# A gated delta rule on one core: decay exponents spread as rows by DMA, queries left unnormalised, keys scaled in place

### What is the reference?

```python
def _l2norm(x, eps=1e-06):
    return x * jax.lax.rsqrt(jnp.sum(x * x, axis=-1, keepdims=True) + eps)

def _chunk_gated_delta_rule(q, k, v, g, beta):          # CHUNK = 64, DK = DV = 128
    q = _l2norm(q)
    k = _l2norm(k)
    q = q.transpose(0, 2, 1, 3) * DK ** (-0.5)
    ...
    v_beta = v * beta[..., None]
    k_beta = k * beta[..., None]
    g = jnp.cumsum(g, axis=-1)
    dg = g[..., :, None] - g[..., None, :]
    decay = jnp.tril(jnp.exp(jnp.tril(dg)))
    M = -jnp.tril(jnp.einsum('bhnik,bhnjk->bhnij', k_beta, k) * decay, k=-1)
    T = solve_triangular(eye - M, jnp.broadcast_to(eye, M.shape), lower=True)
    v_new = jnp.einsum('bhnij,bhnjd->bhnid', T, v_beta)
    k_cumdecay = jnp.einsum('bhnij,bhnjd->bhnid', T, k_beta * jnp.exp(g)[..., None])

    def step(state, inp):
        q_i, k_i, v_i, kcd_i, g_i, dm_i = inp
        attn = jnp.where(lower_incl, jnp.einsum('bhik,bhjk->bhij', q_i, k_i) * dm_i, 0.0)
        vn = v_i - jnp.einsum('bhik,bhkv->bhiv', kcd_i, state)
        inter = jnp.einsum('bhik,bhkv->bhiv', q_i * jnp.exp(g_i)[..., None], state)
        out = inter + jnp.einsum('bhij,bhjv->bhiv', attn, vn)
        ...
...
# B, S, H = 8, 512, 256; NK = 16 key heads, NV = 32 value heads, KCONV = 4
qkvz = (hidden_states @ W_qkvz).reshape(B, S, NK, 2 * DK + 2 * R * DV)
...
conv = sum((xp[:, j:j + S, :] * conv_weight[:, j] for j in range(KCONV)))
mixed = jax.nn.silu(conv)
...
core = _chunk_gated_delta_rule(q, k, v, g, beta)
x = core * jax.nn.silu(z.astype(jnp.float32))
x = x * jax.lax.rsqrt(jnp.mean(x * x, axis=-1, keepdims=True) + EPS) * norm_weight
return x.reshape(B, S, VD) @ W_out
...
x = _layernorm(x + attention(x)); x = _layernorm(x + ternary_ffn(x))
```

### What does the change do?

- Decay: the cumulated exponents of the columns' side stay float32, are turned once by TensorE and lie in DRAM; each step a DMA spreads 1024 of them over all 128 partitions (`grow`), GpSimd's affine select writes -1e30 over the masked half, and eight Exp instructions, one for each unit, add the other exponent as a bias (`gcol`) and write the decay. The mask product, the row products and their bank are gone.
- Queries: they aren't normalised. Their SiLU writes the buffer that the Gram and state products read; the sum of squares is added, scaled, to the epsilon of the output's norm.
- Keys: the inverse norms go to DRAM and come back spread over the partitions; VectorE multiplies the keys with them in their channel layout. ScalarE copies the turned keys for `kw`, and GpSimd puts the inverse norm into the factor of `kw`.
- No turns back, no copies of them. PSUM banks and `ORDER` are laid out anew.

```diff
             m["vec"] = sa("vec", [128, ITS, SMALL])
             m["cw"] = sa("cw", [128, NK, 4 * TAPS])
-            m["rows_dram"] = nc.dram_tensor("rows_scratch", (ITS, 2, 3, R, S), bf16, kind="Internal").ap()
+            m["rowv"] = sa("rowv", [128, ITS, NU])
+            m["rows_dram"] = nc.dram_tensor("rows_scratch", (ITS, NC, R, C), f32, kind="Internal").ap()
+            m["rk_dram"] = nc.dram_tensor("rk_scratch", (1, NC * C), f32, kind="Internal").ap()
             m["wout_dram"] = nc.dram_tensor("wout_scratch", (NK, 128, R, H), f32, kind="Internal").ap()
             gates(nc, io, m)
             delta_rule(nc, io, m)
...
         ba_mm, ba_out, x_ready, abs_ready, exp_a, exp_abs = (signal(f"g_{n}") for n in ("ba_mm", "ba_out", "x", "abs", "expa", "expabs"))
-        graw_ready, cum_mm, cum_out, dl_ready, parts_ready = (signal(f"g_{n}") for n in ("graw", "cum_mm", "cum_out", "dl", "parts"))
+        graw_ready, cum_mm, cum_out, dl_ready = (signal(f"g_{n}") for n in ("graw", "cum_mm", "cum_out", "dl"))
         turn_mm, turn_out, chain = signal("g_turn_mm"), signal("g_turn_out"), signal("g_chain")
         rows_out = [signal(f"g_rows_out{w}", 16) for w in range(2)]
         wout_ready, wout_out = signal("g_wout"), signal("g_wout_out", 16)
-        NTURN = 2 * NB // 4
         block = ctx.enter_context(nc.Block())
         loads = [
...
         def rows_to_dram(engine, w):
 
-            engine.wait_ge(turn_out.sem, (w + 1) * NTURN // 2)
-            dst = rows_dram.rearrange("(k b) w q h s -> w q k h b s", b=B)
-            for q in range(3):
-                for b in range(B):
-                    engine.dma_start(dst[w, q, :, :, b, :], rows[q * NV:(q + 1) * NV, w, b * S:(b + 1) * S])\
-                        .then_inc(rows_out[w].sem, 16)
+            engine.wait_ge(turn_out.sem, w + 1)
+            dst = rows_dram.rearrange("(k b) n h i -> b n k h i", b=B)
+            for b in range(w * B // 2, (w + 1) * B // 2):
+                for n in range(NC):
+                    engine.dma_start(dst[b, n], rows[n * NV:(n + 1) * NV, b, :]).then_inc(rows_out[w].sem, 16)
 
...
-            for g in range(NTURN):
-                w, n0 = g // (NTURN // 2), g % (NTURN // 2) * 4
-                pe.wait_ge(parts_ready.sem, w + 1)
-                if g >= 2:
-                    pe.wait_ge(turn_out.sem, g - 1)
-                for n in range(4):
-                    last = nc.tensor.transpose(pt[g % 2][0:3 * NV, n * C:(n + 1) * C],
-                                               parts[:, n0 + n, w, :, :].rearrange("p q h -> p (q h)"), identb[:, :])
+            for w in range(2):
+                pe.wait_ge(cum_out.sem, w + 1)
+                for i in range(B // 2):
+                    b = w * B // 2 + i
+                    last = nc.tensor.transpose(pt[w][:, i * C:(i + 1) * C], gs[:, b * NC:(b + 1) * NC, :].rearrange("p n h -> p (n h)"),
+                                               ident[:, :])
                 last.then_inc(turn_mm.sem, 1)
 
...
+            for w in range(2):
+                act.wait_ge(turn_mm.sem, w + 1)
+                nc.scalar.activation(rows[:, w * B // 2:(w + 1) * B // 2, :], pt[w][:, :].rearrange("p (b c) -> p b c", c=C),
                                      ACT.Copy).then_inc(turn_out.sem, 1)
...
-                link(nc.vector.tensor_copy(parts[:, :, w, 0, :], src[:, :, :]))
-                link(nc.vector.tensor_tensor(r1[:, :, :], src[:, :, :], parts[:, :, w, 0, :], ALU.subtract))
-                link(nc.vector.tensor_copy(parts[:, :, w, 1, :], r1[:, :, :]))
-                link(nc.vector.tensor_tensor(r1[:, :, :], r1[:, :, :], parts[:, :, w, 1, :], ALU.subtract))
-                nc.vector.tensor_copy(parts[:, :, w, 2, :], r1[:, :, :]).then_inc(parts_ready.sem, 1)
-                if w == 0:
-                    ve.wait_ge(parts_ready.sem, 1)
+            for b in range(B):
+                for h in range(R):
+                    o = rowv[:, :, :].rearrange("p (k b) (n h) -> p b h n k", b=B, n=NC)[:, b, h]
+                    i = hj[:, :, :].rearrange("p (b n) (k h) -> p b h n k", b=B, h=R)[:, b, h]
+                    nc.vector.tensor_copy(o, i)
             ve.wait_ge(more_in.sem, 16 * (len(loads) - FIRST))
             nc.vector.tensor_scalar(wout[:, :, :], wout[:, :, :], nwt[:, 0:1], None, ALU.mult).then_inc(wout_ready.sem, 1)
 
 
...
         expo_eps = sb("expo_eps", [128, 5, NC])
         wo = [sb(f"wo{p}", [128, R, H]) for p in range(2)]
         small = [sb(f"small{p}", [128, NC, KINDS, R]) for p in range(2)]
         cws = [sb(f"cws{p}", [128, 4 * TAPS]) for p in range(2)]
-        lrow = sb("lrow", [6, R, NC, C], bf16)
-        rrow = sb("rrow", [6, R, NC, C], bf16)
+        grow = sb("grow", [128, NU, C])
+        gcol = [sb(f"gcol{p}", [128, NU]) for p in range(2)]
         conv = [sb(f"conv{c}", [128, S]) for c in range(4)]
+        qsum = sb("qsum", [128, ITS, NC])
+        qeps = sb("qeps", [128, NC])
+        junk = sb("junk", [128, NU, D], bf16)
         ssq = sb("ssq", [128, 2, NC])
-        ssqe = sb("ssqe", [128, 2, NC])
-        rn = sb("rn", [128, 2, NC])
...
-        proj_bank, z_bank = (ps[6], ps[7], ps[6], ps[7]), (ps[6], ps[5])
-        turn_bank, back_bank = (ps[5], ps[6], ps[5], ps[7]), (ps[5], ps[6])
-        gram_bank, decay_bank = (ps[5], ps[7]), (ps[7], ps[7])
-        o_turn_bank, out_bank = (ps[6], ps[5]), (ps[5], ps[5])
-
+        proj_bank = (ps[7], ps[5], ps[5], ps[6])
+        z_bank = (ps[7], ps[7])
+        turn_bank = (ps[7], ps[5], ps[7], ps[6])
+        gram_bank = (ps[6], ps[7])
+        o_turn_bank = (ps[6], ps[7])
+        out_bank = (ps[7], ps[6])
 
...
         proj_mm, tap_first, tapped, silued, z_ready = signal("proj_mm", 4), signal("tap_first", 4), signal("tapped", 12), signal("silued", 4), signal("z_ready", 2)
         z_mm = signal("z_mm", 2)
 
-        turn_mm, squares, eps_in, rnorm, normed = signal("turn_mm", 4), signal("squares", 2), signal("eps_in", 2), signal("rnorm", 2), signal("normed", 2)
-        back_mm, kq_ready, vt_ready, kw_ready = signal("back_mm", 2), signal("kq_ready", 2), signal("vt_ready", 2), signal("kw_ready", 2)
-
-        gram_mm, decay_mm, decay_ready, attn_ready, sys_ready, sys_diag, sys_rounded = (
-            signal(n, 2) for n in ("gram_mm", "decay_mm", "decay_ready", "attn_ready", "sys_ready", "sys_diag", "sys_rounded"))
+        turn_mm, squares, eps_in, rnorm, keys_copied = signal("turn_mm", 4), signal("squares", 2), signal("eps_in"), signal("rnorm"), signal("keys_copied")
...
+            at(-2, ("x_copy", g1)) + at(0, ("u_first", g1)) + at(-1, ("ks_mm", 1)) + at(0, ("tap", V1), ("conv", V0, 1), ("t_first", g1),
+               ("t_first_copy", 1), ("t_first_copy", 0), ("project_z", g1)) + at(1, ("split", 1)) + at(0, ("z", g1)) + at(1, ("split", 2))
+            + at(0, ("conv", V1, 1)) + at(-1, ("residual", 1), ("out", 0)) + at(0, ("p_mm", 0)) + at(-1, ("y", 1)) + at(1, ("split", 3))
+            + at(-1, ("y_copy", 1), ("qs_mm", 1)) + at(0, ("rnorm", Q), ("p", 0), ("t_mm", 0)) + at(-1, ("update_mm", 1)) + at(0, ("u_mm", 0),
+               ("t_copy", 0), ("conv", V0, 2)) + at(-1, ("q_part", 1), ("state", 1)) + at(0, ("p_mm", 1), ("u_copy", 0), ("p", 1), ("conv", V1, 2))
+            + at(-1, ("intra_mm", 1), ("ks_mm", 2)) + at(0, ("t_mm", 1), ("u_mm", 1), ("conv", V0, 3), ("t_copy", 1)) + at(1, ("project", K))
+            + at(0, ("p_mm", 2), ("silu", V0), ("conv", V1, 3)) + at(1, ("project", Q)) + at(0, ("kw", 0)) + at(-1, ("out", 1))
+            + at(1, ("mask_row", g0)) + at(0, ("u_copy", 1)) + at(-1, ("qs_mm", 2)) + at(1, ("tap", K)) + at(0, ("p", 2)) + at(1, ("tap", Q))
+            + at(0, ("t_mm", 2)) + at(-1, ("residual", 2)) + at(0, ("u_mm", 2), ("low", g0)) + at(-1, ("y", 2)) + at(0, ("t_copy", 2))
+            + at(-2, ("out_mm", g1)) + at(-1, ("load_wout", 0)) + at(0, ("silu", V1)) + at(1, ("conv", K, 1), ("conv", Q, 1), ("conv", K, 2),
+               ("conv", Q, 2), ("conv", K, 3)) + at(-1, ("gate", g0)) + at(1, ("split", 4)) + at(2, ("load", 0)) + at(-1, ("y_copy", 2))
+            + at(0, ("p_mm", 3)) + at(-1, ("q_part", 2), ("intra_mm", 2)) + at(0, ("turn", V0), ("p", 3), ("u_copy", 2)) + at(-1, ("update_mm", 2))
+            + at(-2, ("added", g1)) + at(-1, ("o_square", g0), ("o_rnorm", g0)) + at(1, ("silu", K)) + at(-1, ("state", 2)) + at(0, ("t_mm", 3),
+               ("vt", 0), ("u_mm", 3), ("t_copy", 3), ("turn", V1), ("u_copy", 3)) + at(1, ("turn", K)) + at(0, ("p_mm", 4)) + at(1, ("squares", K))
+            + at(0, ("vt", 1)) + at(-1, ("out", 2), ("ks_mm", 3), ("qs_mm", 3)) + at(0, ("p", 4)) + at(-1, ("residual", 3)) + at(0, ("t_mm", 4),
+               ("t_copy", 4), ("u_mm", 4)) + at(-1, ("q_part", 3)) + at(1, ("rnorm", K), ("store_norm", 0), ("load_norm", 0))
+            + at(-1, ("o_norm", g0), ("y", 3), ("y_copy", 3)) + at(0, ("u_copy", 4), ("p_mm", 5)) + at(-1, ("o_turn", g0)) + at(0, ("p", 5))
```

(167 more changed lines are left out.)

111 lines of the change are left out of this document (43 added, 68 removed).

### Where does the old version spend its time?

The page is one execution under the profiler, slowest core; times in us unless marked ns, Lnnn a source line. Parts: engine busy times, 40 slices in busy tenths (PEclk is TensorE's granted clock), DMA queues, the critical chain, the costliest instruction groups (busy, mean ns, idle before and its releaser), DMA issues. The chain is left out here.

```text
span 4882.9 us, 140476 instructions
## 1 busy us (share of the span) xinstructions
PE 4634.1 (95%) x45578; PEld 3958.0 (81%) x45578; DVE 3673.0 (75%) x6752; ACT 3718.7 (76%) x10197; POOL 3057.6 (63%) x3690
## 2 busy tenths in 40 slices
PE   3599999999999999999999999999999999999587
PEld 3488888888888888888888888888888888888476
DVE  5477787777777787787778778787877878787454
ACT  1488888888888888888888888888888888888343
POOL 0466666666666666666666666666666666666143
PEclk9799999999999999999999999999999999999799
DMA  3211111111111111111111111111111111111000
GB/s 113 90 41 52 46 45 52 39 52 39 52 47 44 52 39 52 39 52 48 43 52 39 52 39 52 50 41 52 39 52 39 52 50 41 52 39 44 29 14 22
DMA packets 112100, 229.97 MB, mean 47 GB/s; under 512 B 9264, under 2 KB 24752, under 8 KB 112048
## 3 DMA queue, kind: packets, MB, share of 16 engines
q1 hardware_dynamic: 110896, 228.51, 14.4%
q10 hardware_dynamic: 1152, 0.79, 0.1%
HBM read 219.30 MB, written 9.96 MB: 47 GB/s over the span
## 5 line engine op out<-in xcount | busy, mean ns | idle before, releaser
L838 DVE SCALAR_TENSOR_TENSOR conv<-ps,cws,conv 128x511 f32<-128x511 f32 (+2 forms) x1536 | 1094.9, 741 | 73.5 <-ACT conv L731 73.5
L879 DVE CAST_PREDICATED pl<-masks,ps 128x512 f16<-128x512 uint16 x768 | 546.6, 712 | 535.5 <-PE ps L617 519.9
L529 PE MATMUL ps<-xb,wb 128*128 128x512 f32 x3072 | 843.3, 410 | 52.5 <-POOL xb L1008 49.0
L1014 POOL TENSOR_TENSOR xo<-xo,zs 128x512 f32<-128x512 f32 x256 | 327.4, 1279 | 891.3 <-DVE xo L930 891.3
L529 PEld LDWEIGHTS ps<-xb,wb 128*128 128x128 f32 x3072 | 543.7, 190 | 144.5 <-issue 48.3
L784 ACT ACTIVATE t<-ps 128x512 f16<-128x512 f32 x768 | 462.6, 602 | 171.0 <-PE ps L625 161.0
L731 ACT ACTIVATE conv<-ps,cws 128x512 f32<-128x512 f32 x512 | 349.9, 683 | 246.5 <-PE ps L529 240.0
L1008 POOL TENSOR_TENSOR wb<-wst,wb 128x512 fp32r<-128x512 f32 x384 | 491.8, 1281 | 30.9
L714 PE MATMUL ps<-wo,xt 128*128 128x256 f32 x2048 | 498.0, 386 | 3.4 <-ACT xt L817 2.6
L788 ACT ACTIVATE u<-ps 128x512 f16<-128x512 f32 x768 | 465.0, 605 | 0.0
L736 ACT ACTIVATE conv<-conv 128x512 f32<-128x512 f32 x512 | 322.4, 630 | 180.2 <-DVE conv L838 178.7
(11 more groups left out here) (161 smaller groups left out, 12201.0 us busy)
## 6 DMA issues: line engine op xcount, KB each, us to landing
wst<-in_Wqkvz SPq DMA_DIRECT2D x128, 768.0 KB, 4.8
xst<-in_xT SPq DMA_DIRECT2D x128, 512.0 KB, 5.5
wo<-wout_scratch SPq DMA_DIRECT2D x128, 256.0 KB, 5.4
gxb<-in_xT SPq DMA_DIRECT2D x8, 512.0 KB, 3.5
wout<-in_W_out SPq DMA_DIRECT2D x1, 4096.0 KB, 15.4
yacc<-in_x_tok SPq DMA_DIRECT2D x2, 2048.0 KB, 19.6
wout_scratch<-wout SPq DMA_DIRECT2D x1, 4096.0 KB, 12.5
out<-fob SPq DMA_DIRECT2D x8, 512.0 KB, 3.0
```

The lines of the kernel that those rows point to most:

```text
L529: last = nc.tensor.matmul(proj_bank[c][:, :], wb[:, pw, k * WCOL + c * D:k * WCOL + (c + 1) * D], xb[:, px, k * S:(k + 1) * S], start=(i = ...
L838: nc.vector.scalar_tensor_tensor(out=conv[c][:, back:S], in0=proj_bank[c][:, 0:S - back], scalar=cws[p][:, c * TAPS + 3 - back:c * TAPS + ...
L879: nc.vector.copy_predicated(halves(pl[l], l, 0), mask[:, None, :, :].broadcast_to([128, NU, C // (4 << l), 2 << l]), packed(p_bank, l)).th ...
```

### How long did it take before?

| what | value |
|---|---|
| time, median of 3 runs | 4886.9 us (4884.82 to 4887.08) |
| the profiled execution: time, span | 4884.65 us, 4882.9 us |
| busy over the span: PE, PEld, DVE, ACT, POOL | 95%, 81%, 75%, 76%, 63% |
| mean granted TensorE clock | 0.982 |
| one step of the main loop, L666 of chunk 0 to the next one | 34.17 us (from 1999.83 to 2034.00) |
| L569, PE, turning keys and queries back | x1024, 158.5 us busy |
| L592 and L597, PE, mask and rows of the decay | x256 and x1024, 98.6 and 100.5 us busy |
| L764, ACT, copies of the turned keys and queries out of PSUM | x256, 141.3 us busy, 622 ns each |
| L759, ACT, copy of turned values, 128x512 | x256, 151.8 us busy, 593 ns each |
| L752, ACT, squares with their accumulator reads | 268.9 and 212.5 us busy |
| L845, DVE, scaling by the inverse norms | x256, 176.0 us busy, 687 ns each |
| L988, POOL, affine select, 128x512 | x256, 163.3 us busy, 638 ns each |
| L973, POOL, the power -0.5 | x256, 257.9 us busy, 1007 ns each |
| wo<-wout_scratch, 256 KB, issue to landing | 5.4 us median |

### What was predicted before the run?

The prediction took TensorE to bound the main loop (busy 4187.67 of 4200 us). Its sum was 4887 - 293 (removed work) - 10 (gates' stage) + 64 (new waits) = 4648, rounded to 4645 us, range 4575 to 4760.

### Did it help?

Run time went down by 3.8%.

The changed kernel takes 4699.96 us in the median (4696.27 to 4702.37, 4 runs) against 4886.2 us: 0.9618 of the time, 95% interval 0.9602 to 0.9635, which is 186 us less. Its profiled execution took 4700.91 us.

The account below looks back on a forecast made before the run.

Parts of the forecast that it names:

- What leaves PE comes off the time, as long as nothing else gets in its way: Main loop: turns back and decay product leave TensorE, 2.29 us a step, 293 us over 128 steps, 6.0%.
- The allowance of 0.5 us a step for new waits: Main loop: TensorE's waits on ScalarE's copies and on the banks show, 0.5 us a step, 64 us added.
- ScalarE's load: Main loop: ScalarE gains about 0.6 us a step, to 28.6 of 31.9 us, 90%.
- the waits on ScalarE's copies: Main loop: with ScalarE at 90%, some of these TensorE waits show; with the banks' waits 0.5 us a step.
- the way to the other side: Keys wait for a DRAM store and load, some 5 us each; given little, with 0.05 for slower overall.
- the slow case: 5 us open each step before the Gram products, 640 us added, about 5230 us; given little chance.
- The gates' stage: This stage loses most of its turns and splits, an estimated 10 us off.

### Why the prediction came out as it did

The forecast of 4645 us (4575 to 4760) was 55 us too low against 4700, and the measured time lies inside the range. Its parts fared differently, and that they add up so near is partly luck, as the last paragraph of this section shows.

**The main cause of the result.** 2.29 us of TensorE work a step left a queue that was full (996.99 of 1000 us busy, at a granted clock of 1.00), and the list of stages and the PSUM banks were laid out anew so that little else held the freed place. 1.15 us a step stayed off, 146 of the 186 us; of what came back as waits, 0.50 us a step lay ahead of the Gram products. Neither half paid alone: the old kernel with 1.40 us a step of the same work left out fell by 18 us only, where 179 us were removed, and the changed kernel with 2.2 us a step put back on TensorE rose by 178 us to 4906 us, above the old kernel. The old kernel with less work still had one turn back, the mask product, their shared bank and the chain of norm, turn and copy; so what the new order, the new banks and the missing chain are worth each for itself wasn't tried.

**"What leaves PE comes off the time, as long as nothing else gets in its way": the arithmetic held, the reason was incomplete.** The price of the removed work was right (2.29 us a step, from the start of each group of products to the start of the next). But the 99.7% of TensorE was read as its being the only bound. In the 11 us of a step in which this work lies, ScalarE was busy for 10.55 us, 2.57 of them two loads of its function table, and VectorE for 9.60; the forecast used the loop's averages of 82% and 79%, which hide this. The mask product also waited there until VectorE had read the PSUM bank that it shares: its weight load stood 0.17 us for that, and the turn of the keys ahead of it took 0.56 us to the next start, with all four products and with one alone. And there the state's chain (residual on VectorE, copy on ScalarE) ran beside the removed products, within 0.3 us of them: the copy of the last chunk started at 2027.69 us and took 0.40 us, and TensorE's product that reads it started at 2028.36 us. In the old order with the work cut on TensorE, ScalarE and VectorE at once the time was still 4822 us, and the two waits that TensorE had left were for this residual and this copy, 0.4 us each a step. The Trainium skill, "Perfetto Trace Analysis", section "Identifying the Most-Contended Engine", says to optimize the engine with the highest occupancy first and warns that TensorE's busy share is no good measure of how near it is to its limit; here TensorE was the engine to relieve, and 1.40 us a step of relief gave 18 us until the order was changed.

**The allowance of 0.5 us a step for new waits: too small and put down mostly to the wrong engine.** The step got 1.15 us shorter, not 1.79. ScalarE's load rose as forecast (866.63 x 32.97 / 1000 = 28.6 us a step, the number in the forecast), but it cost nothing that shows: with two wide Exps instead of eight with a bias ScalarE had 4% of the time more to spare and the kernel took 4723.6 us, against 4728.4 us for the changed kernel in the other set (the same program as the 4700 us, run again later). Of the waits on ScalarE's copies that the forecast named, one is there, for the copy `qe`: 11.6 us in 60 steps, 0.19 us a step, and the shorter Exps left it as it was (11.7 us in 61). What cost was the way of the keys: norms to DRAM, back over all partitions, one pass of VectorE, then the Gram products. With a resident tile in place of the round trip the kernel took 4623.0 us, 105 us less, and gave back 0.52 us a step, the size that the forecast had allowed for everything.

**The round trip of the norms, named as the way to the other side: the mechanism was right, the size was not.** The forecast put the store and the load at some 5 us each, and the slow case at 5 us open in each step. A step of the changed kernel's trace:

```profile
1998.45 0.34 SPq L500 DMA_DIRECT2D rk_scratch<-rn  x1
1999.91 0.34 SPq L505 DMA_DIRECT2D rk<-rk_scratch  x1
...
2004.01 1.08 DVE L833 TENSOR_TENSOR kq<-conv,rk 128x512 f32<-128x512 f32 x1 [1.08 <-DMA rk<-rk_scratch]
```

From the issue of the store to the pass of the keys it is 5.56 us in all (the store lands 1.4 us after its issue, the load 3.9, both medians), with TensorE held for 0.47 us. The new list covers nearly all of it. The forecast gave it little chance and left it out of the likeliest case, though about 0.5 us of it (0.87 us in the other set) was there.

**A term that was missing: the stride.** The inverse norms lie four to a token, so each chunk reads every fourth of them. The 128x512 pass takes 1075 ns so and 693 ns with the same norms read in a row, and that moved the time from 4728 to 4678 us (on two chips, with the load landing after 4.1 us on both). The forecast never priced this pass apart from the others. The Trainium skill, "SBUF — State Buffer", section "Door 1: The DMA port swizzle", says that SBUF has lines of 16 bytes and that each access that crosses into a new line pays. Every fourth float32 is one in each line; the trace agrees, 1075 against 693 ns.

**The gates' stage: 10 us forecast, about 28 measured.** The first projection starts at 137.62 us instead of 163.10. The splits of the exponents (10 passes of VectorE, 99.24 to 108.6 us) and 64 turns with 16 copies gave way to 8 turns with 2 copies, and each of the two queues issues 16 transfers in 10.3 us instead of 24 in 15.9 us. The issues weren't in the sum. This was read from the traces and not tried by itself. Another 9.5 us came off the loop's drain and the feed-forward part. Against the 10 us of the forecast that is 28.3 + 9.5 - 10 = 28 us more gain, while the waits took (1.14 - 0.5) x 128 = 82 us more than allowed: the two misses are of opposite sign and leave the 55 us.

### What carries over to other kernels?

A queue that is 99.7% busy need not be the only bound: cut one step of the loop into stretches of some microseconds, and where another engine is as full as it, or a chain ends within some tenths of a microsecond of the work to be removed, expect little of its removal until the list of stages and the banks are laid out for it. Look at the weight loads' waits too: here they showed a wait for a bank that the products' own row hid. Price a round trip through DRAM by the work that still stands between it and its reader, and lay out what DMA spreads in the order in which it will be read. Where a kernel hangs on a DMA's landing, its time can differ between two sets of runs (28 us here), so the control belongs in the same set, on the same chip, as the variants.

### What did the hardware show beside this?

The same changed kernel took 4700.0 us in one set of runs (ratio 0.9618, 0.9602 to 0.9635) and 4728.4 us in another (0.9677, 0.9660 to 0.9693), while the kernel before took 4886.2 and 4883.8 us. The intervals don't meet. The load of the norms landed 0.2 us later in the second; one wait grew from 0.5 to 0.87 us a step. Why it lands later, and whether the chip has to do with it, isn't known.

In every second step of the changed kernel a float16 pass of VectorE that reads two SBUF tiles, `u<-a,mask`, takes 1.38 us instead of 0.41 and holds TensorE for 0.52 us. It then ends 0.27 us behind a GpSimd pass that had started before it (timeline of VectorE, GpSimd and TensorE):

```profile
2010.20 0.41 DVE L854 TENSOR_TENSOR u<-a,mask 128x512 f16<-128x512 f16 x1
...
2011.31 1.27 POOL L1016 TENSOR_TENSOR wb<-wst,wb 128x512 fp32r<-128x512 f32 x1
...
2011.47 1.38 DVE L854 TENSOR_TENSOR u<-a,mask 128x512 f16<-128x512 f16 x1 [0.21 <-issue]
...
2012.91 0.40 PE L583 MATMUL ps<-ident,u 128*128 128x128 f16 x4 [0.52 <-DVE u L854]
```

The Trainium skill, "SBUF — State Buffer", section "Who interferes with whom", says that a VectorE instruction with two SBUF inputs contends with a GpSimd instruction that reads SBUF, and that the one that comes second waits for the whole of the other. The trace agrees: 2011.31 + 1.27 = 2012.58 us, and the pass of VectorE ends at 2012.85. The kernel without the round trip of the norms has the order turned round:

```profile
1007.37 0.42 DVE L854 TENSOR_TENSOR u<-a,mask 128x512 f16<-128x512 f16 x1 [0.16 <-issue]
```

```profile
1007.44 1.50 POOL L1015 TENSOR_TENSOR wb<-wst,wb 128x512 fp32r<-128x512 f32 x1
```

There VectorE's pass starts 0.07 us ahead of GpSimd's and takes 0.42 us, GpSimd's takes 1.50 us instead of 1.27, and TensorE's wait for `u` is gone. No run changed this order and nothing else.
